# q and k of the next batch projected at steps 9 and 10 and stacked with four loads each; LayerNorm of h2 on GpSimd alone

### Which function is being tuned?

```python
h = _layernorm(x) * (1 + ca) + sa
x = x + ga * attention(h)          # q, k, v; softmax(q k^T / 4 + rel_bias, causal); y @ W_proj + b_proj
h = _layernorm(x) * (1 + cb) + sb  # "h2" in the kernel
x = x + gb * experts(h)            # top 2 of 8, silu(h1) * h3, low-rank terms
```

### What does the change do?

The transposes of the next batch's input (hT0, hT1) move to the end of step 5 and the middle of step 8, and q and k each move one step forward, to 9 and 10. The stores to `qk_d` take another layout, and q is stored in three pieces (low, high, low) instead of two, so that a load can fetch two neighbouring pieces at once: four loads of twice the size replace eight, for q, k, q1 and k1. For h2, ScalarE's four normalising operations at step 11 and GpSimd's two that made their shift go; GpSimd does subtraction and scaling itself, with `normalise`, which it already runs on the next batch's input. On VectorE, the long reads of a task that ended the step before are placed ahead of the third bias addition instead of behind it. The last batch's own ending, on VectorE, only has its waits moved.

```diff
-AUX_MID = {0: "q1", 1: "k1", 2: "ytr2", 3: "v0", 5: "v1", 6: "ytr3", 7: "yT1", 9: "hT0", 10: "q", 11: "k",
+AUX_MID = {0: "q1", 1: "k1", 2: "ytr2", 3: "v0", 5: "v1", 6: "ytr3", 7: "yT1", 8: "hT1", 9: "q", 10: "k",
            12: "ytr0", 13: "h2T0", 14: "lg", 15: "pos"}
-AUX_END = {6: "yT0", 7: "pr0", 8: "pr1", 9: "hT1", 13: "h2T1", 14: "ytr1"}
+AUX_END = {5: "hT0", 6: "yT0", 7: "pr0", 8: "pr1", 13: "h2T1", 14: "ytr1"}
...
+QK_ROWS = [(1, 0, 1), (0, 1)]
...
-                sp.dma_start(d[0], part_hi[i][:].bitcast(F32)).then_inc(stored[i], 16)
-                sp.dma_start(d[1], part_lo[i][:].bitcast(F32)).then_inc(stored[i], 16)
-                sp.wait_ge(stored[i], 32 * n)
+                for s, part in enumerate(QK_ROWS[i]):
+                    sp.dma_start(d[s].rearrange("d h t -> h d t"), (part_lo if part else part_hi)[i][:].bitcast(F32)
+                                 ).then_inc(stored[i], 16)
+                sp.wait_ge(stored[i], 16 * len(QK_ROWS[i]) * n)
                 for hh in range(2):
-                    for blk in range(4):
-                        part = blk % 2 if i == 0 else blk // 2
-                        rows = slice(64 * hh + D * blk, 64 * hh + D * (blk + 1))
-                        src = d[part].rearrange("(r a d) t -> a d r t", a=2, d=D)[hh]
-                        dst = (q_st[m][rows, hh:HH:2, :] if i == 0 else k_st[m][rows, :, :]).bitcast(F32)
-                        sp.dma_start(dst, src).then_inc(stacked[i], 16)
+                    for two in range(2):
+                        rows = slice(64 * hh + 2 * D * two, 64 * hh + 2 * D * (two + 1))
+                        first = 1 - two if i == 0 else 0
+                        src = d[first:first + 2].rearrange("s d (r a) t -> a (s d) r t", a=2)[hh]
+                        dst = q_st[m][rows, hh:HH:2, :] if i == 0 else k_st[m][rows, :, :]
+                        sp.dma_start(dst.bitcast(F32), src).then_inc(stacked[i], 16)
...
-                    if i == NORM_STEP and kind in ("loop", "last"):
-
-                        act.wait_ge(shift_step, 2 * b)
-                        for tt in range(TT):
-                            ins = nc.scalar.activation(rows[:, tt, 0:C], x1[:, tt, :], ACT.Identity, bias=shift[:, tt:tt + 1],
-                                                       scale=rstd[1][:, tt:tt + 1])
-                        ins.then_inc(normed[1], 1)
...
+                    early = [name for name in step_tasks(kind, i - 1, [AUX_END]) if name in LONG]
+                    for name in early:
+                        task(kind, b, name)
                     if kind != "end":
                         add_bias(kind, b, i, (2,))
                     for name in reads_of(kind, i, 0):
-                        task(kind, b, name)
+                        if name not in early:
+                            task(kind, b, name)
...
                     pool.wait_ge(x1_done, p + 1)
-                    deviations(1, p + 1)
-                    pool.wait_ge(rstd_done[1], p + 1)
-                    g.tensor_tensor(shift[:], mv[1][:, :, 0], rstd[1][:], ALU.mult).then_inc(shift_step, 1)
-                    pool.wait_ge(shift_step, 2 * p + 1)
-                    g.tensor_tensor(shift[:], k.zeros[:], shift[:], ALU.subtract).then_inc(shift_step, 1)
-
+                    normalise(1, p + 1, x1, h2)
                     pool.wait_ge(normed[1], p + 1)
                     g.tensor_tensor(h2, h2, mod_row[:, 2:3, :].to_broadcast([P, TT, C]), ALU.mult).then_inc(h2_scaled, 1)
...
-        qk_d = [[dram(f"qk_d{i}{m}", [2, P, T]) for m in range(2)] for i in range(2)]
+        qk_d = [[dram(f"qk_d{i}{m}", [len(QK_ROWS[i]), D, HH, T]) for m in range(2)] for i in range(2)]
```

More of the change, by code:

```diff
@@ L87 @@
 LONG = ["q", "k", "q1", "k1", "v0", "v1", "pr0", "pr1", "lg", "pos"]
-NORM_STEP = 11
 LAG = 2
@@ L199, in attention @@
         var = [sb(f"var{i}", [P, TT]) for i in range(2)]
-        shift = sb("shift", [P, TT])
         rstd = [sb(f"rstd{i}", [P, TT]) for i in range(2)]
@@ L279, in attention @@
             [sem(f"{n}{i}") for i in range(2)] for n in ("stats_done", "mv_done", "var_done", "rstd_done", "normed"))
-        shift_step = sem("shift_step")
         mod_b_set, x1_done, h2_scaled, h2_done, rows_named, rows_free = (
@@ L478, in scores @@
                     for i in range(2):
-                        pe.wait_ge(stacked[i], 128 * (2 * b + m + 1))
+                        pe.wait_ge(stacked[i], 64 * (2 * b + m + 1))
                 for j in TILE_ORDER:
@@ L628, in task @@
                     if kind != "pro":
-                        act.wait_ge(stored[i], 32 * (nth_part(kind, b, name) - 1))
+                        act.wait_ge(stored[i], 16 * len(QK_ROWS[i]) * (nth_part(kind, b, name) - 1))
                     nc.scalar.activation(part_hi[i][:], aux[:, :], ACT.Identity, bias=k.bqk[:, 2 * i + m:2 * i + m + 1]
@@ L843, in _ @@
             v.memset(k.carry[:], 0.0)
-            v.memset(k.zeros[:], 0.0)
             v.memset(k.bp_parts[:].bitcast(F32), 0.0).then_inc(bp_step, 1)
@@ L899, in modulate @@
             def modulate(n):
-                dve.wait_ge(rstd_done[1], n)
+                dve.wait_ge(mv_done[1], n)
+                dve.nop(nofuse=True)
                 for tt in range(TT):
@@ L908, in modulate_end @@
             def modulate_end(n):
+                dve.wait_ge(rstd_done[1], n)
                 dve.wait_ge(h2_scaled, n)
+                dve.nop(nofuse=True)
                 for tt in range(TT):
@@ L1513, in build @@
             k.xin = sb(inner, "xin", [P, TT, C])
-            k.zeros = sb(inner, "zeros", [P, TT])
             k.bp_parts = sb(inner, "bp_parts", [P, C], F32R)
```

### What does the profiler show before the change?

One profiled execution on the slowest core, in us unless ns is written; L12 is line 12 of the kernel. 1 busy time (PEld: TensorE's weight loads), 2 busy tenths in 40 slices (PEclk: granted clock), 3 DMA queues, 4 the chain that ended last, 5 costly groups with the idle time before them and its releaser, 6 DMA issues. The chain is left out here.

```text
span 1076.0 us, 22591 instructions
## 1 busy us (share of the span) xinstructions
PE 917.2 (85%) x6666; PEld 733.2 (68%) x6666; DVE 649.2 (60%) x2108; ACT 602.1 (56%) x1413; POOL 411.8 (38%) x409
## 2 busy tenths in 40 slices
PE   6687897997998997998989975148999999999996
PEld 3264575665665665765756654148999998999996
DVE  3785675765876776776767752244555555556553
ACT  2286676675775785775776750034445545545443
POOL 1043311512413333234123140405657656667545
PEclk9899898998999999998998995569999999999998
DMA  7788746746836846666466511476757747656443
GB/s 226 133 180 211 194 111 108 205 105 123 216 92 148 194 98 179 131 132 182 110 120 172 119 76 59 141 246 176 211 126 179 203 108 202 151 133 150 89 88 51
DMA packets 98049, 158.14 MB, mean 147 GB/s; under 512 B 12916, under 2 KB 58741, under 8 KB 97070
## 3 DMA queue, kind: packets, MB, share of 16 engines
q1 hardware_dynamic: 80862, 124.13, 46.6%
q0 software_dynamic: 17104, 33.10, 13.4%
HBM read 104.23 MB, written 65.76 MB: 158 GB/s over the span
## 5 line engine op out<-in xcount | busy, mean ns | idle before, releaser
L654 ACT ACTIVATE probs<-s_bank,neg_max 128x512 f32<-128x512 f32 (+3 forms) x512 | 254.9, 540 | 106.1 <-DVE neg_max L928 104.9
L928 DVE CUSTOM_DVE_ANT_0 s_bank<-s_bank,bias_w 128x512 f32<-128x512 f32 (+3 forms) x512 | 241.0, 511 | 43.3 <-PE s_bank L489 35.7
L510 PE MATMUL t_bank<-ident,probs 128*128 128x128 f32 x1280 | 213.3, 282 | 14.8 <-DVE probs_t L937 7.3
L489 PE MATMUL s_bank<-k_st,q_st 128*128 128x512 f32 (+3 forms) x512 | 175.2, 386 | 50.9 <-DMA k_st<-qk_d 25.3
L510 PEld LDWEIGHTS t_bank<-ident,probs 128*128 128x128 f32 x1280 | 148.2, 145 | 49.4 <-issue 15.8
L663 ACT COPY probs_t<-t_bank 128x512 f32<-128x512 f32 (+1 forms) x256 | 123.9, 484 | 66.5 <-PE t_bank L510 66.4
L1281 PE MATMUL h_bank<-x_hi,w_hi 128*128 128x256 f32 x560 | 158.4, 283 | 1.5 <-DVE x_lo L1399 1.5
L1281 PE MATMUL h_bank<-x_lo,w_hi 128*128 128x256 f32 x560 | 159.1, 284 | 0.0
L1345 ACT ACTIVATE silu<-h_bank,b 128x256 f32<-128x256 f32 x140 | 66.6, 476 | 165.2 <-PE h_bank L1281 165.2
L1281 PE MATMUL h_bank<-x_hi,w_lo 128*128 128x256 f32 x560 | 158.7, 283 | 0.0
L489 PEld LDWEIGHTS s_bank<-k_st,q_st 128*128 128x128 f32 x512 | 90.1, 196 | 97.0 <-ACT probs L654 55.0
(11 more groups left out here) (186 smaller groups left out, 1545.5 us busy)
## 6 DMA issues: line engine op xcount, KB each, us to landing
q_st<-qk_d SPq DMA_DIRECT2D x128, 128.0 KB, 4.7
k_st<-qk_d SPq DMA_DIRECT2D x128, 128.0 KB, 4.5
rows_d<-pad_d SPq DMA_DIRECT2D x24, 521.0 KB, 6.7
raw<-in_w_all SPq DMA_DIRECT2D x48, 256.0 KB, 3.4
tile_m<-rows_d SPq DMA_DIRECT2D x35, 265.0 KB, 4.0
tile_x<-rows_d SPq DMA_DIRECT2D x36, 256.0 KB, 3.4
qk_d<-part_hi SPq DMA_DIRECT2D x32, 256.0 KB, 3.9
qk_d<-part_lo SPq DMA_DIRECT2D x32, 256.0 KB, 4.7
```

The costliest lines, as they stand in the source:

```text
L489: mm = pe.matmul(s_bank[n % 4][:, col:col + w], q_st[m][:, hl, j * P:(j + 1) * P], k_st[m][:, hl // 2, 0:w], start=True, stop=True)
L510: mm = pe.transpose(t_bank[n % 2][:, col:col + P], probs[h % 4][:, src:src + P], k.ident[:])
L654: nc.scalar.activation(probs[i % 4][:, P_AT[j]:P_AT[j] + w], s_bank[(3 * i + slot) % 4][:, col:col + w], ACT.Exp, bias=neg_max[:, i % 4, j ...
L928: v.tensor_tensor_reduce(s, s, k.bias_w[:, i, T - w:T], -1.0, BIG, ALU.add, ALU.min, neg_max[:, i % 4, j:j + 1]).then_inc(biased, 1)
```

### How long did it take before?

| what | value |
|---|---|
| time, median of 3 runs | 1074.81 us (1068.23 to 1077.52) |
| profiled execution | 1077.83 us, span 1076.0 us |
| busy: PE, DVE, ACT, POOL | 85%, 60%, 56%, 38% of the span |
| mean granted clock of TensorE | 0.936 of full speed |
| one load `k_st<-qk_d`, from issue to landing | 4.5 us median, 128 loads |

### What did the forecast say?

It took TensorE to run almost without a gap except at batch passages, where k's stack sets the stall. Savings of 25 + 10 + 6, about 41 us, less 5 us for new waits, gave 1039 us, range 1024 to 1060.

### Did it help?

New time over old: 1.039, so slower.

The changed kernel takes 1116.38 us (1113.35 to 1119.55, 4 runs) beside 1076.16 us for the kernel before: a ratio of 1.039, 95% interval 1.0352 to 1.0429. By these medians it is 40 us slower, where 36 us faster was forecast. The profiled execution has a span of 1111.6 us.

What follows compares the result with a forecast made beforehand.

Steps and rivals of the forecast that it cites:

- k lands some 8 us sooner: Passage between batches: one step forward gives about 4.5 us, halved loads save half of 3.60 us for q and for k.
- the stall ahead of the next batch should go: TensorE's 3 to 5 us stall before the next batch's first score matmul vanishes at all seven passages, 25 us or so.
- 10 us less of slow running: After each of the seven passages TensorE's matmuls run slowly for a while; about 1.5 us each is saved, 10 us.
- TensorE's waiting for h2 should mostly go: h2 comes sooner with GpSimd normalising, so most of TensorE's 8.0 us wait goes; the sum counts 6 us.
- the 35 us that the prediction gave to stall and slow running: At the seven passages: 25 us or so of stall and 10 us of slow running are saved.
- taken off 5 us for all such waits: Deduction for waits that come up where the old ones vanish, mostly for softmax on ScalarE and VectorE: 5 us.
- The rival named by the prediction: End of step 5: TensorE waits 5 us per batch at hT0; with late loads, about 1080 us; no chance of its own.
- Its other half: Passage between batches: larger loads land later, half the old stall stays; with the hT0 wait nothing is won, about 1080 us.

### Why was the prediction wrong?

In each batch q and k are stored to DRAM and loaded back in the layout that TensorE's score matmuls read; that is called the stack here, and heads 8 to 15 (q1, k1) have one of their own. h2 is the output of the second LayerNorm.

**The main cause.** The change stores q and k to DRAM through a view whose outermost index counts 8 heads, and such a store kept only half of the DMA engines busy. The busy share of the 16 engines while only these stores ran was 0.52 to 0.54, at 195 GB/s, against 0.97 at 371 GB/s for the plain rows of before; mostly 8 packets were in flight at once instead of 16, each of 2 KB and 84 ns as before; q's stores landed 4.81 us after their issue instead of 1.89 us. With nothing but this altered back in the changed kernel (weights reordered so that the same bytes go to the same layout as 128 plain rows), the time fell from 1116.4 us to 1065.6 us, the share rose to 1.01 and TensorE's stalls for the stack vanished but for the one at the start and one of 6.35 us at the first passage. With nothing but an outermost index of 8 brought into the kernel before, by padding behind each head, its time rose by 7% to 1150 us. The Trainium skill's page "DMA: Bandwidth & Descriptors", section "Why a DMA increments its semaphore by 16 and not by 1", says that a DMA runs on the largest number of engines, up to 16, that divides the slowest dimension of both its sides; for 8 heads against 128 partitions that is 8, and the share of about one half agrees.

**The step that failed: "k lands some 8 us sooner".** The prediction added one step of 4.5 us (a batch has 16) to 3.6 us of issue time saved on loads, so that the stall ahead of the next batch should go, and left the stores out, as if they cost what they had. The loads did become cheaper to issue, but by 1.1 us a projection (2.51 us instead of 3.60 us) and not by half. Each store cost 0.62 us or more to issue instead of 0.33 to 0.43 us and landed later, and q's and k's stacks run one behind the other on one queue. In the batch looked at, from q's first store to the last k load issued, they took 20.5 us instead of 16.2 us, which eats nearly the whole step; with plain stores into the same layout it was 15.8 us. Over the seven passages from one batch to the next the stall fell from 31.9 us to 19.9 us; it should have gone.

**A place that the prediction did not look at.** q1 and k1, which the change does not move, go through the same stack at steps 0 and 1 and are needed at step 7. In the kernel before they were in time in every batch. In the changed kernel TensorE waits for them in all eight batches, 27.5 us in all, more than it won at the passages. GpSimd's scatter of rows to DRAM was waited for up to 8.5 us at a time, where 4.4 us was the longest before and 4.0 us with plain stores. The prediction also counted on 10 us less of slow running; TensorE was busy 930 us instead of 917 us with as many matmuls, at a mean granted clock of 0.929 instead of 0.936.

**"TensorE's waiting for h2 should mostly go": the wrong sign.** It rose from 8.0 us to 20.1 us. The prediction set 4.86 us of GpSimd's own work against 5.7 us of waiting for ScalarE. With the earlier steps (hT0, hT1, q and k moved forward), h2 comes as late with ScalarE's normalisation as with GpSimd's (18.2 and 18.3 us from the addition that makes its input to the end of h2): ScalarE came free sooner, so that GpSimd's wait for it was 4.4 us and no longer 6.0 us. What changed is when TensorE asks for h2: 15.7 us after that addition with GpSimd's normalisation, 17.2 us with ScalarE's, which puts off softmax by 1.08 us. With the earlier steps and ScalarE's normalisation kept, TensorE's wait for h2 was 7.9 us in all, so the rise came with GpSimd's normalisation and not with the steps. The statistics that GpSimd needs came later too: it waited 5.17 us for them after the addition, 3.54 us before, as VectorE stood first for ScalarE's half of q (2.48 us). With the two plain stores and eight loads of before in the changed kernel, GpSimd's normalisation gave 1073.9 us and ScalarE's 1057.8 us; in the two traces most of that difference was not idle time but matmuls at a lower granted clock, 0.89 over one batch, against 0.98 to 1.00. Why the clock fell in that batch and not in others with the same wait stays open.

**What was right, and what the waits behind it cost.** The earlier steps are worth something. With them alone, and the stores, loads and normalisation of before, the kernel took 1057.8 us, a ratio of 0.984 (0.978 to 0.990), some 17 us of the 35 us that the prediction gave to stall and slow running. The stall ahead of the next batch does go once k is in time: with plain stores in the changed kernel none was left at six of the seven passages. Yet that run took 1065.6 us, above the forecast range of 1024 to 1060 us. So the stores' shape is not the whole of the miss. In that run TensorE waited 22.1 us for VectorE's copies of the transposed probabilities instead of 7.3 us, and 20.1 us for h2 instead of 8.0 us; the prediction had taken off 5 us for all such waits. With the earlier steps alone TensorE waited 2.63 us at step 0 of the batch looked at for such a copy, where it had waited 0.55 us. VectorE itself had stood idle for 3.99 us ahead of it with no releaser named, and what held it was not tried. The rival named by the prediction, the transpose hT0 waiting for its normalised input, did not show: all of TensorE's idle time ahead of these transposes is 1.2 us. Its other half, that the larger loads land later and half of the old stall stays, came true for another reason: 19.9 us of 31.9 us stayed, but the loads' median landing was 5.0 us, not far from the 4.5 us of before.

**The account**, by ratios to the kernel before and 1075 us: earlier steps -1.6% (-17 us); GpSimd's normalisation +1.2% (+13 us); three pieces and four loads with plain stores -0.8% (-8 us); the shape of the stores +5.0% (+54 us). Together +3.9%, 42 us. Each share but the first is the difference of two runs, and each carries 0.6 to 0.7% of doubt: the first is clear of that, the second about twice it, the third hardly above it, and the last beyond question. The shares hold for this order; brought into the kernel before, with its old steps, the shape of the stores cost 7.0%.

### What carries over to other kernels?

When a layout in DRAM is changed to make loads larger, price the store as well: look at the outermost index of both sides of the DMA, and at the busy share of the DMA engines while it runs alone. Here a share that stopped at one half, with nothing else in flight, was a transfer on half the engines, and reordering the producer's columns made it plain rows again. Look at every user of a helper that is changed, not only at the call that the change is about: q1 and k1 had little slack and were hit by the same stack. And when one stall is taken away, price the waits behind it from the rows: here they came to several times what the prediction had taken off.

### What did the runs show of the hardware that was not expected?

- A store of 256 KB with an outermost index of 8 took SyncE 0.61 to 0.65 us to issue in the median (the changed kernel), one of 128 plain rows 0.35 to 0.43 us (the kernel before). Only 8 and 128 were measured as outermost indices.
- Eight loads of 128 KB took 3.60 us to issue from one layout and 5.05 us from the other, with the same bytes and the same median landing within 0.2 us. In the changed kernel with plain stores a load from the second layout, of twice the size, cost about 0.62 us (2.49 us for four), as with the slow stores (2.51 us), so this does not hang on the store. Its cause was not tried.
- In the changed kernel with the two plain stores and eight loads of before, an idle time of 2.79 us on TensorE was followed by slow transposes (1.09 us for four) in one batch and by none in another (0.63 us), in the same run.
